# Dividing the attention's numerators inside the attention phase, and a packed context

## The diff under test

The quotient is formed inside the attention. For each quarter, SyncE stores one row of denominators for each head to memory, gathers the four rows as 128x16, VectorE takes the reciprocal of that, and SyncE writes it back and spreads it over the 16 rows of each head; GpSimd multiplies the copied numerators in place, and SyncE stores only the 16 rows of each head, so that the context is packed in 2 x 128 rows instead of 4 x 128. VectorE's reciprocal stands in its order five steps after the quarter's last step (for the last quarter, at step 4 of the next group). The very last quarter takes the reciprocal of 128x512 in place and spreads it without memory. SyncE's loads of a later group now follow the previous group's last quarter, inside the next turn. VectorE's and GpSimd's groups are unrolled instead of looped. The denominators phase is gone; the projection loads the context alone and has two products for each 128 tokens. Zeroing of a buffer uses a narrower source in twice as many transfers.

```diff
+INVERSE_LAG = 5
+RUN = SEG * GS // P
...
+        if e % GS == 2 and e // GS >= INVERSE_LAG:
+            q, t = steps[e // GS - INVERSE_LAG]
+            if t == (q + 1) * SB_PER_QUAD - 1:
+                schedule.append(("inverse", q))
     schedule += [("values", NSTEP - 1), ("norm", QUADS - 1)]
+    inverse_at = schedule.index(("scores", (INVERSE_LAG - 1) * GS))
...
+                def spread_inverses(j, q):
+                    n = j * QUADS + q
+                    if n == NG * QUADS - 1:
+                        sp.wait_ge(inv_done, n + 1)
+                        for m in range(GS):
+                            sp.dma_start(spread[m * 32:m * 32 + HD, q % 2], inv[m * 32 + HD:(m + 1) * 32]
+                                         ).then_inc(inv_moved[q % 2], 16)
+                        return
+                    sp.wait_ge(num_done, n + 2)
+                    for m in range(GS):
+                        sp.dma_start(den_rows[n, m:m + 1], num[m * 32 + HD:m * 32 + HD + 1, q % 2]).then_inc(den_out, 16)
+                    sp.wait_ge(den_out, 16 * GS * (n + 1))
+                    sp.dma_start(den_c[:, q % 2], den_rows[n].rearrange("m (c n) -> (m c) n", n=RUN)).then_inc(den_in[q % 2], 16)
+                    sp.wait_ge(inv_done, n + 1)
+                    sp.dma_start(inv_rows[n].rearrange("m (c n) -> (m c) n", n=RUN), inv_c[:, q % 2]).then_inc(inv_out, 16)
+                    sp.wait_ge(inv_out, 16 * (n + 1))
+                    for m in range(GS):
+                        sp.dma_start(spread[m * 32:m * 32 + HD, q % 2], inv_rows[n, m].partition_broadcast(HD)
+                                     ).then_inc(inv_moved[q % 2], 16)
+
                 def store(j, q):
...
+                    sp.wait_ge(scaled, j * QUADS + q + 1)
+                    for m in range(GS):
+                        sp.dma_start(ctx_rows[g_ // 2, at + m * HD:at + (m + 1) * HD, bass.ds(b_ * SEQ + q * SEG, SEG)],
+                                     num[m * 32:m * 32 + HD, q % 2]).then_inc(out_stored[q % 2], 16)
...
                 def run(jm, je, um, ue):
+                    if je:
+                        spread_inverses(je - 1, QUADS - 1)
+                        store(je - 1, QUADS - 1)
+                        if je - 1 + NB < NG:
+                            load(je - 1 + NB, (ue - 1) % NB)
                     if je is not None:
                         for q in range(QUADS - 1):
+                            spread_inverses(je, q)
                             store(je, q)
                     if jm is not None:
                         shift(jm, um)
-                    if je is not None:
-                        store(je, QUADS - 1)
-                        if je + NB < NG:
-                            load(je + NB, ue)
...
+                def scale(j, q):
+                    pool.wait_ge(inv_moved[q % 2], (j * (QUADS // 2) + q // 2 + 1) * 16 * GS)
+                    pool.tensor_tensor(num[:, q % 2], num[:, q % 2], spread[:, q % 2], ALU.mult).then_inc(scaled, 1)
...
+                            if t == (q + 1) * SB_PER_QUAD - 1 and je * QUADS + q > 0:
+                                scale(je - (q == 0), (q - 1) % QUADS)
...
+                def inverse(j, q):
+                    if j * QUADS + q == NG * QUADS - 1:
+                        dve.wait_ge(num_done, NG * QUADS + 1)
+                        dve.reciprocal(inv[:], num[:, q % 2]).then_inc(inv_done, 1)
+                        return
+                    dve.wait_ge(den_in[q % 2], (j * (QUADS // 2) + q // 2 + 1) * 16)
+                    dve.reciprocal(inv_c[:, q % 2], den_c[:, q % 2]).then_inc(inv_done, 1)
+
+                def run(jm, je):
+                    for at, (kind, n) in enumerate(order(jm, je)):
+                        if je and at == inverse_at:
+                            inverse(je - 1, QUADS - 1)
...
+                        elif kind == "inverse":
+                            inverse(je, n)
...
-def denominators_phase(nc, ctx_rows, inv_rows):
...
+HALVES = HEADS * HD // P
...
-                        for g in range(GROUPS):
+                        for g in range(HALVES):
                             mm = pe.matmul(y_ps[:, u, a // 2, (a % 2) * D:(a % 2 + 1) * D], cn[u][:, g, a * P:(a + 1) * P],
-                                           w_o[:, g], start=(g == 0), stop=(g == GROUPS - 1))
+                                           w_o[:, g], start=(g == 0), stop=(g == HALVES - 1))
```

More of the change, by code:

```diff
@@ L170, with attention_phase @@
 M_LEAD = 1.1
+INVERSE_LAG = 5
+RUN = SEG * GS // P
 LOADS = 16 * (2 * len(QK_PAIRS) + 1)
-def attention_phase(nc, qk_parts, v_rows, shift_rows, ctx_rows, ident_f, ident_b, tri_st, tri_ts, later=()):
+def attention_phase(nc, qk_parts, v_rows, shift_rows, ctx_rows, den_rows, inv_rows, ident_f, ident_b, tri_st, tri_ts, later=()):
     m_units = []
@@ L232, in attention_phase @@
         num = s.sb("num", [P, 2, SEG])
+        inv = s.sb("inv", [P, SEG])
+        den_c, inv_c = s.sb("den_c", [P, 2, RUN]), s.sb("inv_c", [P, 2, RUN])
+        spread = s.sb("spread", [P, 2, SEG])
         mx_ps = s.ps("mx_ps", [P, 2, 1024])
@@ L242, in attention_phase @@
         st_filled, exp_done, pv_done = s.sem("st_filled"), s.sem("exp_done"), s.sem("pv_done")
-        num_done, tri_done, exp_seen = s.sem("num_done"), s.sem("tri_done"), s.sem("exp_seen")
+        num_done, tri_done = s.sem("num_done"), s.sem("tri_done")
+        den_out, den_in, inv_out = s.sem("den_out"), [s.sem("den_in0"), s.sem("den_in1")], s.sem("inv_out")
+        inv_done, scaled, inv_moved = s.sem("inv_done"), s.sem("scaled"), [s.sem("inv_moved0"), s.sem("inv_moved1")]
         out_stored = [s.sem("out_stored0"), s.sem("out_stored1")]
@@ L253, in groups, with unrolled @@
             run(None, NG - 1, None, (NG - 1) % NB)
+        def unrolled(run):
+            for r in range(NG + 1):
+                run(r if r < NG else None, r - 1 if r else None)
         def order(jm, je):
@@ L282, in shift @@
                                  ).then_inc(sh_in[u], 16)
+                def spread_inverses(j, q):
[17 more added lines that the diff above has]
+                                     ).then_inc(inv_moved[q % 2], 16)
                 def store(j, q):
                     b_, g_ = j // GROUPS, j % GROUPS
[L286 to L289, removed]
+                    at = g_ % 2 * GS * HD
+                    sp.wait_ge(scaled, j * QUADS + q + 1)
+                    for m in range(GS):
+                        sp.dma_start(ctx_rows[g_ // 2, at + m * HD:at + (m + 1) * HD, bass.ds(b_ * SEQ + q * SEG, SEG)],
+                                     num[m * 32:m * 32 + HD, q % 2]).then_inc(out_stored[q % 2], 16)
                 load(0, 0)
@@ L300, in run @@
                         shift(jm, um)
-                    if je is not None:
-                        store(je, QUADS - 1)
-                        if je + NB < NG:
-                            load(je + NB, ue)
                 for r in range(NG + 1):
                     run(r if r < NG else None, r - 1 if r else None, r % NB, (r - 1) % NB)
+                spread_inverses(NG - 1, QUADS - 1)
+                store(NG - 1, QUADS - 1)
                 for u in range(2):
-                    sp.wait_ge(out_stored[u], 16 + 16 * NG * QUADS // 2)
+                    sp.wait_ge(out_stored[u], 16 * GS * (1 + NG * QUADS // 2))
             @block.tensor
@@ L386, in _ @@
                 for u in range(2):
-                    act.sem_inc(out_stored[u], 16)
+                    act.sem_inc(out_stored[u], 16 * GS)
                 for u in range(NB):
@@ L403, in norm @@
                     act.wait_ge(pv_done, j * NSTEP + (q + 1) * (q + 2) * SB_PER_QUAD // 2 + 2)
-                    act.wait_ge(out_stored[q % 2], (j * (QUADS // 2) + q // 2) * 16 + 16)
+                    act.wait_ge(out_stored[q % 2], (j * (QUADS // 2) + q // 2) * 16 * GS + 16 * GS)
                     act.activation(num[:, q % 2], acc_ps[:], ACT.Copy).then_inc(num_done, 1)
@@ L423, in future @@
                     pool.wait_ge(exp_done, j * NE + (n + 1) * GS + 1)
-                    pool.sem_inc(exp_seen, 1)
                     block_ = prob[:, r:r + GS, c0:c0 + P]
                     pool.affine_select(block_, block_, [[0, GS], [1, P]], ALU.is_ge, 0.0, 0, -1).then_inc(tri_done, 1)
-                def run(jm, je, um, ue):
+                def scale(j, q):
+                    pool.wait_ge(inv_moved[q % 2], (j * (QUADS // 2) + q // 2 + 1) * 16 * GS)
+                    pool.tensor_tensor(num[:, q % 2], num[:, q % 2], spread[:, q % 2], ALU.mult).then_inc(scaled, 1)
+                def run(jm, je):
                     if je is not None:
                         for n in range(NSTEP):
-                            if steps[n][1] >= steps[n][0] * SB_PER_QUAD:
+                            q, t = steps[n]
+                            if t >= q * SB_PER_QUAD:
                                 future(je, n)
-                groups(pool.Fori, run)
```

(79 more changed lines are left out.)

## The program it belongs to

```python
def _L0_attn_ref(x, wq, wk, wv, wo):          # 16 heads, 4 key/value heads, HD = 16
    q = (x @ wq.T).reshape(b, s, NKV, GS, HD)
    k = (x @ wk.T).reshape(b, s, NKV, HD)
    v = (x @ wv.T).reshape(b, s, NKV, HD)
    att = jnp.einsum('bsgmd,btgd->bgmst', q, k) / scale
    att = jnp.where(causal, -jnp.inf, att)
    att = jax.nn.softmax(att, axis=-1)
    ctx = jnp.einsum('bgmst,btgd->bsgmd', att, v).reshape(b, s, DIM)
    return ctx @ wo.T
...
x = _layernorm(x + _L0_attn_ref(x, ...), axis=-1)
```

## Where the time went without the edit

| what | number |
|---|---|
| measured, median of 3 | 2929.24 us |
| the profiled execution: its time, its span | 2937.82 us, 2936.1 us |
| stretch 213 to 553 us (attention): TensorE, VectorE busy | 318.86, 252.37 of 340 us |
| stretch 553 to 992 us (attention): TensorE, VectorE busy; granted clock | 410.30, 328.37 of 439 us; 0.99 |
| stretch 1103 to 1130 us: granted clock | 0.55 |
| stretch 1130 to 1220 us (output projection): TensorE, VectorE busy; clock; DMA | 76.34, 52.29 of 90 us; 0.86; 235 GB/s |
| reciprocal of 128x512 in the denominators phase | 3.35 us, starts at 1109.97 us |
| a context store of 256 KB: issue to landing, median and longest | 2.0 and 11.2 us |
| SyncE issues the 13 loads of a group | 442.94 to 448.96 us |

### Its profile

The page is one execution under the profiler, slowest core; times in us unless marked ns, Lnnn a source line. Parts: engine busy times, 40 slices in busy tenths (PEclk is TensorE's granted clock), DMA queues, the critical chain, the costliest instruction groups (busy, mean ns, idle before and its releaser), DMA issues. The chain is left out here.

```text
span 2936.1 us, 36393 instructions
## 1 busy us (share of the span) xinstructions
PE 2240.6 (76%) x10426; PEld 1005.4 (34%) x10427; DVE 1943.6 (66%) x2208; ACT 1501.7 (51%) x2619; POOL 1067.6 (36%) x939
## 2 busy tenths in 40 slices
PE   7469999899999985709999554567777777786676
PEld 4113333333333224606666321123323333232334
DVE  1578777687787503412222368999989898989981
ACT  3006766666766780102222146586757676766441
POOL 2001101001101100040000146889887878887650
PEclk9559999999999997759999766678888888888888
DMA  6950303303300008660011463434242425152410
GB/s 184 112 244 12 42 6 44 39 8 42 40 10 13 13 8 210 172 228 27 30 32 32 144 209 101 112 74 116 59 122 58 123 58 145 40 145 62 111 43 15
DMA packets 172236, 241.28 MB, mean 82 GB/s; under 512 B 39963, under 2 KB 98811, under 8 KB 171148
## 3 DMA queue, kind: packets, MB, share of 16 engines
q1 hardware_dynamic: 161746, 209.11, 30.1%
q10 hardware_dynamic: 7250, 21.80, 1.9%
q0 software_dynamic: 3072, 8.39, 0.9%
HBM read 171.35 MB, written 67.90 MB: 81 GB/s over the span
## 5 line engine op out<-in xcount | busy, mean ns | idle before, releaser
L452 DVE TENSOR_REDUCE att_mx<-att_mx_ps 128x1 f32<-128x1024 f32 (+5 forms) x704 | 662.1, 978 | 226.5 <-PE att_mx_ps L315 146.5
L399 ACT ACTIVATE att_prob<-att_st_ps 128x512 f32<-128x512 f32 (+3 forms) x1280 | 600.5, 537 | 399.6 <-PE att_st_ps L345 389.5
L1972 POOL TENSOR_TENSOR ssm_h<-ssm_du_s,ssm_b_sb 128x512 f32<-128x512 f32 x512 | 636.2, 1270 | 190.5 <-DVE ssm_hc L1858 134.0
L1802 DVE TENSOR_TENSOR_SCAN ssm_h<-ssm_decay,ssm_carry,ssm_h 128x512 f32<-128x512 f32 x448 | 549.8, 1272 | 54.2 <-POOL ssm_h L1972 39.3
L1673 ACT ACTIVATE ssm_decay<-ssm_delta_s,ssm_a_neg 128x512 f32<-128x512 f32 x512 | 351.0, 688 | 312.1 <-DVE ssm_h L1802 310.8
L328 PE MATMUL att_mx_ps<-att_ka,att_qa 96*128 96x512 bf16 (+3 forms) x1280 | 384.3, 376 | 85.5 <-DVE att_mx L452 49.2
L426 POOL TENSOR_SCALAR_AFFINE_SELECT att_prob<-att_prob 128x512 f32<-128x512 f32 x128 | 81.2, 634 | 940.4 <-ACT att_prob L399 940.4
L345 PE MATMUL att_st_ps<-att_qa,att_ka 99*128 99x512 bf16 (+3 forms) x1280 | 380.3, 353 | 33.3 <-ACT att_prob L399 19.8
L358 PE MATMUL att_acc_ps<-att_prob,att_va 128*32 128x512 f32 (+3 forms) x2560 | 301.3, 542 | 4.9 <-POOL att_prob L426 4.9
L1858 DVE TENSOR_TENSOR ssm_hc<-ssm_h,ssm_c_ps 128x2048 f32<-128x2048 f32 x128 | 290.1, 2266 | 2.4 <-PE ssm_y_ps L1550 1.4
L345 PEld LDWEIGHTS att_st_ps<-att_qa,att_ka 99*128 99x128 bf16 x1280 | 108.6, 97 | 345.6 <-ACT att_prob L399 240.8
(11 more groups left out here) (218 smaller groups left out, 2652.6 us busy)
## 6 DMA issues: line engine op xcount, KB each, us to landing
ssm_delta_s<-delta_rows SPq DMA_DIRECT2D x128, 256.0 KB, 4.6
ssm_du_s<-du_rows SPq DMA_DIRECT2D x128, 256.0 KB, 6.7
att_qa<-qk_parts SPq DMA_DIRECT2D x48, 256.0 KB, 10.0
moe_w<-in_ew ACTq DMA_DIRECT2D x1, 8192.0 KB, 23.3
ctx_rows<-att_num SPq DMA_DIRECT2D x32, 256.0 KB, 2.0
wo_num<-ctx_rows SPq DMA_DIRECT2D x8, 1024.0 KB, 7.3
wo_inv<-inv_rows SPq DMA_DIRECT2D x32, 256.0 KB, 9.7
moe_w<-in_ew SPq DMA_DIRECT2D x1, 8192.0 KB, 41.9
```

The costliest lines, as they stand in the source:

```text
L399: act.activation(prob[:, e % PRING, c0:SEG], st_ps[:, e % 3, c0:SEG], ACT.Exp, scale=HD ** -0.5).then_inc(exp_done, 1)
L452: dve.tensor_reduce(mx[:, heads[0]:heads[-1] + 1, i, int(t0 > 0)], src, AX.X, ALU.max).then_inc(mx_read, 1)
L1802: dve.tensor_tensor_scan(h[:, k % RING], decay[:, k % DRING], h[:, k % RING], 0.0 if first else carry[:, k:k + 1], ALU.mult, ALU.add).then ...
L1972: pool.tensor_tensor(h[:, k % RING], du_s[:, c % 2, j], b_sb[:, g], ALU.mult).then_inc(drive_done, 1)
```

## A guess before measuring

TensorE was taken as the attention's limit, in lockstep with VectorE's row maxima, and as busy again in the output projection. Sum: 2929 - 45 + 85 + 10 - 8 = 2971 us; predicted 2970, 2895 to 3005 eight times in ten.

## Measured

Run time went up by 3.5%.

The changed kernel takes 3033.45 us (median of 4 runs, 3027.03 to 3035.80) against 2929.05 us (median of 4, 2927.34 to 2935.96): a ratio of 1.0348, with an interval of 1.0325 to 1.0372. It is slower by 104 us, outside the range that was given.

The account below looks back on a forecast made before the run.

Parts of the forecast that it names:

- VectorE's wait behind the loads: Inside the attention: VectorE, then TensorE, stand some 17 us for quarter 0's gather in five groups with loads, 85 us added.
- The stores did not pass the loads: Other side, SyncE's transfers: stores pass the loads or VectorE hardly waits; projection's gain alone shows, 2884 us; faster 0.22.
- TensorE's clock: Inside the attention, with the waits in groups that have loads: some 10 us more while TensorE's clock recovers.
- Eight us back at the group starts: Attention's group starts: about 8 us come back because loads no longer collide with them.
- The output projection and the missing phase: After the attention: eight segments at about 7.5 us instead of 12, start some 10 us earlier; about 45 us saved.

## Review

### Why the forecast had the right side and the wrong size

The kernel became slower, as forecast, but by 104 us instead of 42 (3033.45 instead of 2970 us). The main cause of the outcome is two places in SyncE's fixed order of transfers. With the 13 loads of a later group ahead of the first quarter's denominators, VectorE and TensorE stand for some 17 us in five groups; with the shift (the transfers that bring the next group's row maxima to its queries) behind a store that waits for GpSimd's last multiplication of a group, TensorE waits 63.2 us in eight waits at the group starts, and seven starts take 57.8 us longer in sum. With both moved, and all added work kept, the kernel takes 2880.14 us, 0.9805 of the time before (0.9778 to 0.9832).

**VectorE's wait behind the loads: right.** The forecast had 17 us in each of five groups, 85 us, because the denominators' stores land behind the loads. VectorE waited 16.96, 17.38, 17.37, 16.18 and 17.53 us there, 85.4 in sum. With the loads alone moved behind the spread of the second quarter's inverses the kernel took 2941.01 us, and with the reciprocals alone moved to later steps, and the loads left in place, 2933.79 us; the attention ended at 1160.5 and 1161.5 us instead of 1253.1. So it is the in-order wait, not the traffic. The stores did not pass the loads: four stores of 2 KB took 12.67 us to issue instead of 1.13. The Trainium skill, "DMA: Bandwidth & Descriptors", section "Queues, rings and completion order", says that each DMA engine consumes the descriptors of a ring in ring order; the trace is in line with it, with the gather (the transfer that brings the denominators to VectorE) 14.8 us after the stores' start instead of 3.4. The same section of the Trainium skill has the engines take turns between the rings of different queues; no run here issued the loads from another engine to try that.

**TensorE's clock: right in kind.** Ten us were set down for its recovery. The five groups lost 92.5 us, 7.1 more than VectorE's waits; that all of the 7.1 us are the clock's isn't shown, and if they are, the forecast had 3 us too many for it. In the third group the granted clock is 0.64 in the stretch 505 to 522 us in which TensorE stood, 0.59, near the lower level of 1.2 GHz, from 522 to 528, and 1.00, the upper level of 2.4 GHz, from 528 to 535.

**The late shift: left out, and the step that failed.** The forecast's sum had only one new wait in the attention. It followed SyncE's order up to the loads and the gather, and not to the end of SyncE's turn for a group, where the shift is now issued after the store of quarter 2 (the third of four); it put this wait at nothing without a reason. That store needs GpSimd's product, and GpSimd multiplies a quarter only after the last triangle selection of the next quarter, which for quarter 2 is the end of the group (609.07 us, though the inverses were spread at 581.57). At the start of the fourth group the shift's rows were ready at 602.84 and issued at 613.11; before, they were issued at once, at 546.47, with VectorE done at 546.44. Seven group starts lost 57.8 us, five of them 9.7 to 10.0 us each. With the shift alone issued before that store the kernel took 2966.15 us, 67 us less, 59.7 of them in the attention, and the starts were back at 12.07 us but for the fourth group's.

**Eight us back at the group starts: wrong.** The start of the fourth group was 22.28 us before, against 12.07 for its neighbours, and the forecast laid that to loads issued at the same time. With both places mended, the shift in time and no loads issued from 497.4 us until past this start (552.41 to 572.79 us), it still took 20.38 us: only 1.9 us came back, and VectorE's and GpSimd's groups are unrolled in that kernel as well. TensorE shows there two waits of 3.53 and 4.31 us "for nothing that the profile shows" before, and 3.75 and 2.17 us without loads near it. In the change the late shift covers this wait (23.07 us).

**The output projection and the missing phase: right in kind, undersized.** The forecast had 45 us; from the last copy of the accumulator to the end of the projection it is 84.3 instead of 138.5 us, 54.1 less. A segment was set at 7.5 us and measured 6.4; before it was 12.3 (1167.32 to 1216.66 us in four).

**The sum again, with the measured terms:** -54.1 for the projection, +92.5 for the five groups, +57.8 for the shift makes +96.2 us; the two spans differ by 96.8. The forecast's +42 was this without the 58 us of the shift, with 8 us too many given back, 3 us too many for the clock, and 9 us too few from the projection. The last three nearly cancel: that the kernel with only the shift mended took 2966.15 us, 4 us from the forecast, is in part luck.

### What to carry to other kernels

When an engine that feeds transfers in one fixed order gets a new chain of waits, follow everything that stands behind each wait until the end of that engine's turn: who waits for that later transfer, and what was already ready. A small operation in the order of a busy engine is not priced by its duration (0.25 us here) but by how late its data come, and placing it some steps later can be as good as making the data quicker. The same work that made the kernel 104 us slower in one order made it 1.95% faster than before in another, so a loss by waits says nothing of the work itself.

### What was not expected of the hardware

- Behind 13 loads on the same queue the issue itself is held: SyncE took 12.67 us for four issues of 2 KB that take 1.13 us otherwise, so even a transfer that needs no data from the loads waits, and with it all that SyncE issues later. What it waited for inside the issue isn't shown by the profile.
- The group start at which the loop turns, in which TensorE and ScalarE still have their groups, takes some 8 us more than another (20.38 instead of 12.07 us) with no loads near it. What TensorE does in its two waits there isn't shown by the profile, and no run unrolled that loop, so that the turn is the cause is not shown.
- GpSimd's multiplication of 128x512 in float32 took 1.26 us each time, and 32 of them, with 31 reciprocals and some 400 added transfers, lengthened the attention by nothing: it ended 4.75 us earlier than before once nobody waited in a wrong place.
